# How far the maximum pass runs ahead: raised in single tiles along a chunk, instead of at the change of chunk

**Trace summary.** One profiled execution on the slowest core, in us unless ns is written; L12 is line 12 of the kernel. 1 busy time (PEld: TensorE's weight loads), 2 busy tenths in 40 slices (PEclk: granted clock), 3 DMA queues, 4 the chain that ended last, 5 costly groups with the idle time before them and its releaser, 6 DMA issues.

```text
span 459.3 us, 25725 instructions
## 1 busy us (share of the span) xinstructions
PE 430.9 (94%) x11004; PEld 286.9 (62%) x11004; DVE 379.9 (83%) x841; ACT 386.6 (84%) x818; POOL 178.4 (39%) x508
## 2 busy tenths in 40 slices
PE   8798989999999999999999999899999999999970
PEld 4575557666666676666666675676666666767550
DVE  6797789798989988989888898799898998988017
ACT  5687878899999788898989897798998998989962
POOL 7575546659763222822531311125426111112101
PEclk9999999999999999999999999999999999999996
DMA  5454231122231200200202002000100100000000
GB/s 168 113 154 129 65 85 45 57 59 68 55 84 55 65 4 4 54 4 24 69 5 66 4 4 56 4 3 3 55 5 23 29 5 3 4 4 4 3 4 23
DMA packets 13169, 19.10 MB, mean 42 GB/s; under 512 B 2044, under 2 KB 9588, under 8 KB 13056
## 3 DMA queue, kind: packets, MB, share of 16 engines
q1 hardware_dynamic: 12408, 16.60, 13.4%
q0 software_dynamic: 416, 0.70, 0.8%
q10 hardware_dynamic: 232, 0.16, 0.1%
HBM read 11.63 MB, written 4.19 MB: 34 GB/s over the span
## 4 chain that ended last, share of the span: by engine, by line
PE 68%; ACT 15%; DVE 9%; issue 5%; DMA 1%; POOL 1%; ACTq 0%; DVEq 0%; POOLq 0%
PE t_bank L871 21%; PE t_bank L878 19%; PE s_all L852 19%; ACT probs L712 11%; DVE tile_max L1137 5%; ACT q_aug L729 3%; PE t_bank L938 1%; PE t_bank L818 1%; DVE masked_scores L1150 1%; PE t_bank L940 1%; DMA k_aug<-k_parts_dram 1%; DMA q2l_sb<-in_q2lT 1%; PE t_bank L930 1%; PE t_bank L960 1%; PE t_bank L949 1%
## 5 line engine op out<-in xcount | busy, mean ns | idle before, releaser
L712 ACT ACTIVATE probs<-t_bank 128x512 f32<-128x512 f32 (+3 forms) x640 | 318.1, 534 | 46.0 <-PE t_bank L871 30.3
L871 PE MATMUL t_bank<-q_aug,k_aug 99*32 99x512 bf16 (+3 forms) x2560 | 244.5, 349 | 8.2 <-ACT turned L725 2.9
L1137 DVE TENSOR_REDUCE tile_max<-s_all 128x2 f32<-128x1024 f32 x192 | 229.3, 1218 | 27.3 <-PE s_all L852 24.6
L852 PE MATMUL s_all<-k_aug,q_aug 72*32 72x512 bf16 (+3 forms) x2560 | 237.8, 349 | 3.7 <-DVE tile_max L1137 2.6
L878 PE MATMUL t_bank<-probs,v_head 128*32 128x128 f32 x4352 | 234.4, 272 | 1.7 <-POOL probs L538 0.6
L878 PEld LDWEIGHTS t_bank<-probs,v_head 128*32 128x32 f32 x4352 | 142.3, 110 | 62.5 <-issue 6.1
L852 PEld LDWEIGHTS s_all<-k_aug,q_aug 72*32 72x32 bf16 x2560 | 74.7, 96 | 38.4 <-DVE tile_max L1137 27.0
L871 PEld LDWEIGHTS t_bank<-q_aug,k_aug 99*32 99x32 bf16 x2560 | 75.5, 94 | 30.5 <-ACT q_aug L729 9.4
L1150 DVE CUSTOM_DVE_ANT_0 masked_scores<-s_all,mask 128x128 bf16<-128x128 f32 x192 | 85.8, 486 | 10.4 <-PE s_all L852 3.4
L538 POOL TENSOR_SCALAR_AFFINE_SELECT probs<-probs 128x512 f32<-128x512 f32 x64 | 40.8, 638 | 49.3 <-ACT probs L712 33.3
L526 POOL CAST max_parts<-neg_max 128x4 bf16<-128x4 f32 x63 | 12.2, 193 | 119.6 <-DVE neg_max L1156 119.3
(11 more groups left out here) (130 smaller groups left out, 249.5 us busy)
## 6 DMA issues: line engine op xcount, KB each, us to landing
q_aug<-q_parts_dram SPq DMA_DIRECT2D x14, 288.0 KB
k_aug<-k_parts_dram SPq DMA_DIRECT2D x42, 96.0 KB
k_aug<-k_aug SPq DMA_DIRECT2D x12, 108.0 KB
q_parts_dram<-q_parts SPq DMA_DIRECT2D x10, 128.0 KB, 2.5
k_parts_dram<-k_parts SPq DMA_DIRECT2D x10, 128.0 KB, 2.7
xT_sb<-in_xT SPq DMA_DIRECT2D x4, 256.0 KB, 3.6
x_sb<-in_x SPq DMA_DIRECT2D x16, 64.0 KB, 3.1
out<-z SPq DMA_DIRECT2D x3, 256.0 KB, 2.6
```

Source lines behind the costliest of these rows:

```text
L712: act.activation(probs[:, p + o:p + CW], used_bank(BANK_T[g])[:, o:CW], ACT.Exp).then_inc(t_exped, 1)
L852: mm = pe.matmul(s_bank[i % S_RING][m:m + COL, 0:w], q_aug[0:ROWS, u % Q_RING, r * BT + m:r * BT + m + COL], keys, start=True, stop=c > 0)
L871: mm = pe.matmul(bank[m:m + COL, o:CW], k_aug[0:MAXED, j // BC, h, j % BC * BT + m:j % BC * BT + m + COL], q_aug[0:MAXED, u % Q_RING, o:CW ...
L1137: dve.tensor_reduce(tile_max[:, u % M_RING, r:r + 2, cc], scores, AX.X, ALU.max).then_inc(s_reduced, 1)
```

**Timings so far.**

| | before |
|---|---|
| median of three runs | 461.54 us |
| the profiled execution, its own time | 461.04 us |
| its span | 459.3 us |
| TensorE matmul busy | 430.9 us (94%) |
| ScalarE busy | 386.6 us (84%) |
| VectorE busy | 379.9 us (83%) |
| GpSimd busy | 178.4 us (39%) |
| TensorE on the chain that ended last | 68% |
| mean granted TensorE clock | 0.991 |

**Task.**

```python
q_lat = einsum('bthd,hdl->bthl', Q, q_to_latent)
logits = einsum('bthl,bsl->bhts', q_lat, latent_k) / sqrt(64)
logits = where(causal, logits, -1e30)
attn = softmax(logits)                       # 16 heads, 2048 x 2048, causal
heads = einsum('bhtl,hld->bthd', einsum('bhts,bsl->bhtl', attn, latent_v), v_up)
x = layernorm(x + heads.reshape(b, t, 128) @ Wout.T)
x = layernorm(x + quantised(x) @ quantised(weight).T + bias)
```

**Patch.** Within a chunk the lead is no longer constant: it is interpolated in whole tiles from the chunk's own `LEAD` to that of the next chunk. `F[c * H]` is the first tile of chunk c. In chunks 0 to 3 this gives 16 to 20, 20 to 28, 28 to 36, and 36 throughout. Each step comes in an odd slot: every 16 slots in chunks 0 and 1, every 24 in chunk 2. Nothing else is edited.

```diff
+    def lead(g):
+        c = UNITS[UNIT_OF[g]][0]
+        first, size = F[c * H], F[(c + 1) * H] - F[c * H]
+        return LEAD[c] + (LEAD[min(c + 1, NC - 1)] - LEAD[c]) * (g - first + 1) // size
+
     START = -2
     S_UP_TO = {START - 1: 0}
     for g in range(START, 0):
         S_UP_TO[g] = F[g - START + 1]
     for g in range(NT):
-        S_UP_TO[g] = min(NT, max(S_UP_TO[g - 1], min(g + 1 + LEAD[UNITS[UNIT_OF[g]][0]], S_UP_TO[g - 1] + 1 + g % 2)))
+        S_UP_TO[g] = min(NT, max(S_UP_TO[g - 1], min(g + 1 + lead(g), S_UP_TO[g - 1] + 1 + g % 2)))
```

**After the run.**

| | before | after |
|---|---|---|
| median | 461.75 us (461.06 to 462.53, 4 runs) | 468.81 us (466.69 to 470.55, 4 runs) |
| profiled execution, its own time | 461.04 us | 469.06 us |
| its span | 459.3 us | 467.3 us |
| TensorE matmul busy | 430.9 us | 433.9 us (93%) |
| VectorE busy | 379.9 us | 382.4 us (82%) |

What follows compares the result with a forecast made beforehand. The prediction took TensorE to bound the kernel almost throughout; 0.8 us saved at the changes of chunk after waits, plus 0.3 us in chunk 0, made 1.1 us: 461.5 - 1.1 = 460.4 us, range 458.8 to 462.6.

Steps and rivals of the forecast that it cites:

- TensorE bounds the kernel almost throughout: Whole kernel: late in chunk 3 TensorE is busy 10.00 of 10 us, VectorE 9.35; only TensorE idle time can be saved.
- About 0.6, 0.3 and 0.3 us are saved at the changes of chunk: Near 62, 144 and 266 us: TensorE's waits for the reduction shrink, saving 1.2 us in all.
- Moved tiles meet some waits, which costs a third of the gain: Away from the changes of chunk: moved tiles meet waits for the reduction, cutting the 1.2 us saved to 0.8 us.
- The moved tiles partly fall into TensorE's idle time in chunk 0, for 0.3 us: Chunk 0: four tiles moved there are 1.6 us of work, a sixth falling into idle time, 0.3 us.
- The price of 0.4 us a tile: Chunk 0: TensorE's work for each of the four tiles moved there, about 0.4 us, 1.6 us together.
- The strongest way to the other side: Chunks 1 and 2: odd leads add 0.3 us every sixteen slots, 6 us, giving 466.4 us; chance of over 0.2% slower 0.19.

Runs made afterwards that it cites:

- the changed kernel again: The changed kernel run once more, unedited, on the same chip as the three runs after it: 467.78 us, ratio 1.011 to the kernel before.

**Why the prediction was wrong.**

The main cause, first: the changed schedule adds 20 maximum tiles one at a time, and a tile added so lengthens the kernel on the mean by about what VectorE takes to reduce a tile, 0.6 us, of which 0.22 is TensorE's own work and nearly 0.4 its wait for VectorE to free a score bank. The kernel got slower by a ratio of 1.0135 (461.75 to 468.81 us); from the first exponential to the last it takes 5.5 to 6.2 us more. With 25 of VectorE's pair reductions beside those slots halved, 6.35 us of that stretch were gone (462.61 us in all); with as many halved some tiles away, the whole took 468.12 us, and the changed kernel beside them 467.78.

- *TensorE bounds the kernel almost throughout, so that the change can only save or find idle time of TensorE.* This is the step that failed. It took "busy 10.00 of 10 us" for the only limit. VectorE at about 88% (95.73 of 108.20 us from tile 216 to 384) keeps up only as long as maximum tiles come at one a slot. A pair of tiles takes it 1.22 us to reduce, two slots last about 1.3 us, and the four score banks hold two pairs. A tile that comes a slot early finds its bank still being read. The prediction's way of pricing (no cost for TensorE's work, as it only moves, and 0.4 us for all waits that the moved tiles meet) had no term for that. Measured, the added tiles of chunk 2 cost 4.20 us for seven, and VectorE's busy time over that stretch grew by 4.49. The Trainium skill, "Perfetto Trace Analysis", section "Identifying the Most-Contended Engine", says that the busy share of matmuls is not a good measure of how close TensorE is to roofline, because pipelined matmuls look smaller in the trace. The trace agrees: the share was 107.21 of 108.20 us from tile 216 to 384 before, while weight loads of the maximum pass waited 7.7 us for reductions.
- *About 0.6, 0.3 and 0.3 us are saved at the changes of chunk.* Right only at the last. There 3.0 us came back from tile 384 to 408: the work of eight tiles, 8 x 0.22 = 1.8 us, and some 1.2 us of waits, four times what was forecast; the row that it was read from (270 to 280 us) lay almost wholly ahead of that change, which begins at 277.6 us. At the second change 1.1 us came back from tile 192 to 216, less than the 1.5 us of work of the seven tiles fewer, and TensorE's idle time grew from 0.76 to 1.19 us. At the first the changed kernel lost another 0.2 us from tile 64 to 80.
- *Moved tiles meet some waits, which costs a third of the gain.* Mis-sized: the third was 0.4 us in all. A lone tile of chunk 2 cost 0.60 us on the mean, 0.22 of it work and nearly 0.4 wait, so that the seven there met about 2.7 us of wait, and the seven from tile 80 to 192 cost 4.1 to 4.6 us in all. That outweighs everything saved.
- *The moved tiles partly fall into TensorE's idle time in chunk 0, for 0.3 us.* No such gain showed: the changed kernel was 1.1 to 1.4 us later at tile 64, with four tiles moved in (a rough number: a run with the same schedule, and other reductions only behind tile 48, was 2.6 us late at that tile, where the changed kernel was 1.0 to 1.3). The price of 0.4 us a tile was the length of one recorded group; the groups overlap, and their starts lie 0.22 us apart.
- *The strongest way to the other side: odd leads add a wait of 0.3 us at twenty places, 6 us.* In size this is what happened, and it was given too small a chance. Its mechanism wasn't the main one. With the kernel before at an odd lead throughout, nothing was lost from tile 216 to 384, where the changed kernel loses 4.2 us. It is the steps that cost there, those back to an even lead the most (1.03 us on the mean, against 0.28 for the others); why they differ stays open. Odd leads do cost something of their own: the kernel with them was slower by a ratio of 1.0069, at other places, and why stays open too.

Why were the same tiles cheap at the change of chunk? Not chiefly for the other work there: put as bursts into the middle of the chunks, they made the kernel 1.46 us longer from the first exponential to the last, and its ratio of 1.0012 (0.9979 to 1.0046) can't be told from none. Three tiles in every two slots keep VectorE at work for 13.13 of 13.51 us, so that it spends the idle time which it otherwise keeps, and the eight tiles cost 0.37 to 0.41 us each. A lone tile doesn't: over tiles 216 to 384 VectorE's idle time was 12.47 us before and 12.18 after. That a wait at a lone tile can't be made good later because only four score banks lie between the two engines is argued from these times; no run changed the number of banks. Bursts of two are too short: with the steps in twos 3.8 of the 5.5 us remained, and from tile 216 to 384 they lost 3.87 us where single steps lost 4.2 to 4.3. Of the other 1.7 us, 1.1 lie ahead of tile 80; how much of it belongs to odd leads, how much to the grouping and how much to chance wasn't separated.

**What to carry to other kernels.**

When one engine is busy all the time and its consumer nearly so, with a shallow ring of buffers between them, price a piece of work that is moved into a steady stretch by the engine that takes longer over that piece (here VectorE's 0.61 us against TensorE's 0.22) and not by the busiest. Spreading a peak over a steady stretch can cost more than the peak: here a lone piece paid 0.60 us on the mean and one in a burst of eight about 0.4, since the burst used the consumer's idle time. Whether a deeper ring would have changed that is not shown. Compare the traces between the same pieces of work, not between the same times. To test such a wait, make the consumer's work shorter at the suspected places and, as a control, by as much beside them.

**What the runs showed of the hardware that was not expected.**

The start varied from execution to execution. Over eight traces of seven kernels the first exponential started between 18.50 and 21.25 us. In the four late ones (20.63 to 21.25 us) the first two projections took 1.93 and 1.84 to 1.93 us for eight matmuls each, in the four early ones (18.50 to 19.61 us) 1.06 and 1.04. That is a factor of 1.8, close to the ratio of the two clock levels, 1.2 and 2.4 GHz. In the record of the granted clock, the first entry at the full level stands at 4.3 us in the profile before, at 4.6 us in the changed kernel again, and at 8.9 us in the changed kernel's first profile, about where the slow matmuls end. The rows of the windows show 1.00 (behind the five busy times) for all of that stretch, here in the kernel before and then in the changed kernel, with 14 matmuls in one microsecond and with 8, so durations are the better witness there:

```profile
7.00:8.00 1.00, 1.00 (x14) 0.55 (x14) 0.83 (x2) 0.89 (x2) 0.81 (x1) 1.00 0.29 95
```

```profile
7.00:8.00 1.00, 1.00 (x8) 0.20 (x4) 0.00 (x0) 0.55 (x1) 0.00 (x0) 1.00 0.26 85
```

This is 1.8 of the 8.0 us between the two first profiles, and it is no part of the change. The Trainium skill, "TensorE: Matmul & The Clock Gate", section "What's actually happening", says that the number of slow matmuls at a kernel's start varies between runs of one kernel; the trace agrees, with 1.93 us and 1.06 us for the same eight matmuls of the same kernel.
